# Expert transposes moved between recurrence steps, and weight folding split over three stages, in a vision-tower kernel

### What does this kernel compute?

```python
x = einsum('bsi,hi->bsh', layernorm(h), in_W) + in_b
for l in range(2):
    bx = einsum('bsh,gh->bsg', x, B_W[l]) + B_b[l]
    dx = einsum('bsh,gh->bsg', x, D_W[l]) + D_b[l]
    hs = scan(lambda s, b: tanh(s @ A_W[l].T + b), 0, bx)
    x  = layernorm(x + hs @ C_W[l].T + C_b[l] + dx) * ln_w[l] + ln_b[l]
h = h + einsum('bsh,oh->bso', x, out_W) + out_b
...
for l in range(2):                       # routed network, 16 experts
    shared = t @ Ws[l].T + bs[l]
    routed = t @ Wr[l, route].T + br[l, route]
    t = relu(shared + routed + t)
```

### What does the change do?

The expert transposes leave attention's drain and stand between the second recurrence's main steps, one a step from step 2 to step 33. VectorE copies and adds the shared weights in one operation. For this TensorE's main pass of the second recurrence is written out instead of looped. The folding is cut in parts: two of its four groups of matrices in attention's drain, the sum and product that the first recurrence needs in the first two slots of the norm, all else between the warm steps 1 to 14 of the first recurrence, which waits for `done` only ahead of its main steps.

```diff
@@ both_layers, TensorE
             N.tensor(pe)
-            pe.wait_ge(N.folding.done, 1)
+            pe.wait_ge(F.first_done, 1)
             pe.wait_ge(N.log, N.GROUPS)
             for k in range(WARM):
                 R0.warm_step(pe, k, R0.cleared, R0.summed, R0.stepped)
+                F.beside(pe, k, (N.evicted, TILES))
+            pe.wait_ge(F.done, 1)
...
-            R1.main_pass(pe, R1.summed, R1.stepped, WARM)
+            for k in range(COLS):
+                R1.main_step(pe, k)
+                E.turn(pe, k)
@@ both_layers, VectorE
             N.vector(dve)
-            prepare_experts(m, dve)
+            prepare_route(m, dve)
+            F.keep_second(dve)
             X.vector(dve, R0, R1)
+            E.vector(dve)
@@ attention, TensorE and VectorE
-                        turn_experts(range(3))
+                        pe.wait_ge(S.shifted, GROUPS_T * TILES)
+                        F.turn_first(pe)
...
-                if kind == "drain":
-                    turn_experts(range(3, len(fours)))
...
-                        for g, (l, e) in enumerate(fours):
-                            dve.wait_ge(S.turned, g + 1)
-                            dve.tensor_copy(m.experts[:, l, e:e + 4, 0:HID],
-                                            m.bank[g % 3].rearrange("p (n c) -> p n c", c=128)).then_inc(S.added, 1)
+                        F.keep_first(dve)
@@ FirstNorm.tensor, each slot
-                self.folding.multiply(pe, s)
+                self.folding.product_first(pe, s)
@@ new functions
+    def turn_first(self, pe):
+        m = self.m
+        pe.wait_ge(m.rest_in, m.n_rest)
+        pe.matmul(m.bank[2][:, 0:64], m.rows, self.ident[0:64, 0:64], start=True, stop=True).then_inc(self.small, 1)
+        for g, bank in zip(self.FIRST, m.bank):          # FIRST = (1, 2)
+            for n in range(4):
+                last = self.multiply(pe, g, n, bank)
+            last.then_inc(self.turned, 1)
+    def product_first(self, pe, s):
+        if s == 0:
+            pe.wait_ge(self.weights, 2)
+            product_sums(m, pe, m.bank[2], (D_B0,)).then_inc(self.small, 1)
+        if s == 1:
+            pe.matmul(m.bank[0][:, 0:128], m.wt[:, W_IN, :], m.wt[:, W_B0, :], start=True, stop=True).then_inc(self.small, 1)
+    def beside(self, pe, k, free):
+        if k == 1:
+            pe.wait_ge(*free)
+        if 1 <= k <= 2:
+            for n in range(2 * k - 2, 2 * k):
+                last = self.multiply(pe, self.SECOND[0], n, m.bank[4])
+            ...
+        if 3 <= k <= 6:
+            last = self.multiply(pe, self.SECOND[1], k - 3, m.bank[5])
+            ...
+        if 10 <= k <= 13:
+            if k == 10:
+                pe.wait_ge(self.weights, 4)
+            last = product_sums(m, pe, m.bank[4], ((D_C0, D_C1, D_B1, D_OUT)[k - 10],))
+            ...
+        if k == 14:
+            pe.matmul(m.bank[5][:, 0:128], m.wt[:, W_IN, :], m.wt[:, W_D0, :], start=True, stop=True).then_inc(self.small, 1)
+    def turn(self, pe, k):                               # class Experts
+        g, n = (k - 2) // 4, (k - 2) % 4
+        if within(g, len(self.fours)):
+            l, e = self.fours[g]
+            if n == 0:
+                at_least(pe, self.added, g - 1)
+                pe.wait_ge(m.experts_in[l], 32)
+            last = pe.transpose(m.bank[4 + g % 2][:, 128 * n:128 * n + 128], m.experts[:, l, e + n, 0:HID],
+                                m.const[:, C_IDENT:C_IDENT + 128])
+            if n == 3:
+                last.then_inc(self.turned, 1)
+    def vector(self, dve):
+        for g, (l, e) in enumerate(self.fours):
+            ...
+            dve.wait_ge(self.turned, g + 1)
+            dve.tensor_tensor(m.experts[:, l, e:e + 4, 0:HID], m.bank[4 + g % 2].rearrange("p (n c) -> p n c", c=128),
+                              m.wt[:, W_S0 + l, :].unsqueeze(1).broadcast_to([128, 4, 128]), m.ALU.add)\
+                .then_inc(self.added, 1)
```

More of the change, by code:

```diff
@@ L158, in program @@
         prepare(m, buffers)
-        window_attention(m, buffers)
-        both_layers(m)
+        folding = Folding(m)
+        window_attention(m, buffers, folding)
+        both_layers(m, folding)
         last_mix(m)
@@ L332 @@
 class Folding:
+    FIRST, SECOND = (1, 2), (0, 3)
     def __init__(self, m):
@@ L339, in __init__ @@
             (sem("rest_" + n) for n in ("turned", "weights", "small", "small_out"))
-        self.done = sem("rest_done")
+        self.first_done, self.done = sem("rest_first_done"), sem("rest_done")
         ident, cent = (m.const[:, c:c + 128] for c in (C_IDENT, C_CENT128))
@@ L347, in __init__ @@
         self.jobs, self.ident = jobs, ident
[L348 to L357, removed]
-        if s == 0:
[L359 to L376, removed]
-                last.then_inc(self.turned, 1)
[L378 to L394, removed]
-            dve.wait_ge(self.turned, g + 1)
[L396 to L412, removed]
@@ L415, in prepare_experts, with multiply, keep @@
-def prepare_experts(m, dve):
+        self.second_b0 = m.big1[:, 7 * 4 * CHUNKS:7 * 4 * CHUNKS + 128]
+    def multiply(self, pe, g, n, bank):
+        w, mv, plus = self.jobs[4 * g + n]
+        dst = bank[:, 128 * n:128 * n + 128]
+        if mv is self.ident and not plus:
+            return pe.transpose(dst, w, self.ident)
+        last = pe.matmul(dst, w, mv, start=True, stop=not plus)
+        return pe.matmul(dst, self.ident, mv, start=False, stop=True) if plus else last
+    def keep(self, dve, g, bank):
+        at = W_FIN0 + 4 * g
+        dve.tensor_copy(self.m.wt[:, at:at + 4, :].rearrange("p n c -> p (n c)"), bank[:, :]).then_inc(self.weights, 1)
@@ new lines, in turn_first, with keep_first @@
+    def turn_first(self, pe):
[6 more added lines that the diff above has]
+            last.then_inc(self.turned, 1)
+    def keep_first(self, dve):
+        m = self.m
+        dve.wait_ge(self.small, 1)
+        dve.tensor_copy(m.vec[:, :], m.bank[2][:, 0:64]).then_inc(self.small_out, 1)
+        for n, (g, bank) in enumerate(zip(self.FIRST, m.bank)):
+            dve.wait_ge(self.turned, n + 1)
+            self.keep(dve, g, bank)
@@ new lines, in product_first, with keep_product @@
+    def product_first(self, pe, s):
+        m = self.m
+        if s == 0:
+            pe.wait_ge(self.weights, 2)
+            product_sums(m, pe, m.bank[2], (D_B0,)).then_inc(self.small, 1)
+        if s == 1:
+            pe.matmul(m.bank[0][:, 0:128], m.wt[:, W_IN, :], m.wt[:, W_B0, :], start=True, stop=True).then_inc(self.small, 1)
+    def keep_product(self, dve, s):
+        m = self.m
+        if s == 1:
+            dve.wait_ge(self.small, 2)
+            dve.tensor_copy(m.dvec[:, D_B0:D_B0 + 1], m.bank[2][:, D_B0:D_B0 + 1])
+        if s == 2:
+            dve.wait_ge(self.small, 3)
+            for p, slot in enumerate((m.wt[:, W_B0, :], self.second_b0)):
+                half, other = slice(64 * p, 64 * p + 64), slice(64 * (1 - p), 64 * (1 - p) + 64)
+                dve.tensor_copy(slot[half, :], m.bank[0][half, 0:128])
+                last = dve.memset(slot[other, :], 0.0)
+            last.then_inc(self.first_done, 1)
@@ new lines, in beside @@
+    def beside(self, pe, k, free):
+        m = self.m
+        if k == 1:
[3 more added lines that the diff above has]
+                last = self.multiply(pe, self.SECOND[0], n, m.bank[4])
+            if k == 2:
+                last.then_inc(self.turned, 1)
+        if 3 <= k <= 6:
+            last = self.multiply(pe, self.SECOND[1], k - 3, m.bank[5])
+            if k == 6:
+                last.then_inc(self.turned, 1)
[3 more added lines that the diff above has]
+            last = product_sums(m, pe, m.bank[4], ((D_C0, D_C1, D_B1, D_OUT)[k - 10],))
+            if k == 13:
+                last.then_inc(self.small, 1)
+        if k == 14:
+            pe.matmul(m.bank[5][:, 0:128], m.wt[:, W_IN, :], m.wt[:, W_D0, :], start=True, stop=True).then_inc(self.small, 1)
@@ new lines, in keep_second @@
+    def keep_second(self, dve):
+        m = self.m
+        for n, g in enumerate(self.SECOND):
+            dve.wait_ge(self.turned, 3 + n)
+            self.keep(dve, g, m.bank[4 + n])
+        dve.wait_ge(self.small, 4)
+        dve.tensor_copy(m.dvec[:, D_C0:D_OUT + 1], m.bank[4][:, D_C0:D_OUT + 1])
+        dve.wait_ge(self.small, 5)
+        dve.tensor_copy(m.wt[:, W_D0, :], m.bank[5][:, 0:128])
+        for slot, scale in ((W_B1, V_LW0), (W_D1, V_LW0), (W_OUT0, V_LW1), (W_OUT1, V_LW1)):
+            last = dve.tensor_scalar(m.wt[:, slot, :], m.wt[:, slot, :], m.vec[:, scale:scale + 1], None, m.ALU.mult)
+        last.then_inc(self.done, 1)
@@ new lines, with __init__ @@
+class Experts:
+    def __init__(self, m):
+        self.m = m
+        self.turned, self.added = m.sem("experts_turned"), m.sem("experts_added")
+        self.fours = [(l, e) for l in range(LAYERS) for e in range(0, EXPERTS, 4)]
+    def turn(self, pe, k):
+        m = self.m
```

(55 more changed lines are left out.)

### What did one profiled run look like?

One profiled execution on the slowest core, in us unless ns is written; L12 is line 12 of the kernel. 1 busy time (PEld: TensorE's weight loads), 2 busy tenths in 40 slices (PEclk: granted clock), 3 DMA queues, 4 the chain that ended last, 5 costly groups with the idle time before them and its releaser, 6 DMA issues. The chain is left out here.

```text
span 771.0 us, 23143 instructions
## 1 busy us (share of the span) xinstructions
PE 712.3 (92%) x8977; PEld 477.6 (62%) x8977; DVE 460.3 (60%) x748; ACT 446.7 (58%) x857; POOL 264.8 (34%) x284
## 2 busy tenths in 40 slices
PE   5599999999987989999999889997999799899997
PEld 3466666666654569777776878885555233466664
DVE  3589999999997470257758700001788645255555
ACT  2367777777764457443432556664788667444442
POOL 2988888989850252000000000000000077222220
PEclk9899999999999999999999999998999899799999
DMA  3022213331100460022352300000000000011111
GB/s 91 15 82 78 85 42 102 102 100 49 41 17 1 82 135 21 1 58 58 73 89 87 87 12 0 0 0 1 0 1 0 1 0 0 1 42 42 42 42 54
DMA packets 55062, 33.44 MB, mean 43 GB/s; under 512 B 25066, under 2 KB 51288, under 8 KB 55000
## 3 DMA queue, kind: packets, MB, share of 16 engines
q1 hardware_dynamic: 52086, 31.72, 15.9%
q10 hardware_dynamic: 2914, 0.84, 0.5%
HBM read 20.49 MB, written 4.72 MB: 33 GB/s over the span
## 5 line engine op out<-in xcount | busy, mean ns | idle before, releaser
L1557 ACT ACTIVATE big<-bank,dvec 128x128 f32 x256 | 94.0, 368 | 94.7 <-PE bank L1493 86.2
L1499 PE MATMUL bank<-big,wt 128*128 128x128 f32 (+1 forms) x704 | 137.0, 277 | 0.8 <-ACT wt L1119 0.8
L966 POOL CAST halves<-big 128x512 fp32r<-128x512 f32 x16 | 9.8, 611 | 328.7 <-ACT big L955 328.6
L1499 PEld LDWEIGHTS bank<-big,wt 128*128 128x128 f32 x704 | 107.7, 194 | 1.0 <-issue 0.9
L1493 PE MATMUL bank<-big,wt 128*128 128x128 f32 (+1 forms) x504 | 106.7, 294 | 0.4
L1493 PEld LDWEIGHTS bank<-big,wt 128*128 128x128 f32 x504 | 78.9, 192 | 36.1 <-issue 30.8
L770 ACT ACTIVATE big<-bank 128x1024 f32<-128x1024 f32 x64 | 65.6, 1025 | 40.9 <-PE bank L601 40.9
L700 DVE TENSOR_REDUCE big<-bank 128x16 f32<-128x1024 f32 x64 | 77.9, 1218 | 8.9 <-PE bank L588 8.6
L588 PE MATMUL bank<-big 32*64 32x256 f32 x1024 | 71.2, 393 | 11.8 <-POOL big L817 7.4
L703 DVE TENSOR_TENSOR big<-bank,big 128x1024 f32<-128x1024 f32 x64 | 78.3, 1224 | 3.9
L1750 PEld LDWEIGHTS bank<-big 128*128 128x128 f32 x256 | 47.2, 194 | 32.0 <-ACT big L1777 13.7
(11 more groups left out here) (169 smaller groups left out, 1323.5 us busy)
## 6 DMA issues: line engine op xcount, KB each, us to landing
big<-spread_mix SPq DMA_DIRECT2D x16, 512.0 KB, 5.9
big<-big SPq DMA_DIRECT2D x56, 128.0 KB, 2.0
big<-in_x SPq DMA_DIRECT2D x32, 128.0 KB, 2.4
big<-spread_in SPq DMA_DIRECT2D x16, 256.0 KB, 5.8
out<-big SPq DMA_DIRECT2D x32, 128.0 KB, 1.7
experts<-in_L_ffn_Wr SPq DMA_DIRECT2D x4, 512.0 KB, 4.2
const<-in_consts ACTq DMA_DIRECT2D x1, 450.0 KB, 4.3
spread_in<-wt ACTq DMA_DIRECT2D x8, 32.0 KB, 4.2
```

Of the source, the lines that this page charges most:

```text
L1499: pe.matmul(self.bank[g][par], self.w_b[g], x, start=True, stop=False)
L1557: act.activation(self.state_at(k, g), self.bank[g][par], self.m.ACT.Tanh, bias=self.bias).then_inc(ready[g], 1)
```

### How fast was the old version?

| | |
|---|---|
| median of three runs | 772.9 us |
| profiled execution, its own time | 772.77 us |
| its span | 771.0 us |
| TensorE busy | 712.3 us (92%) |
| VectorE busy | 460.3 us (60%) |
| ScalarE busy | 446.7 us (58%) |
| GpSimd busy | 264.8 us (34%) |
| granted TensorE clock, mean | 0.975 of full |

### What did the forecast say?

Bounds: block ends, and TensorE and ScalarE in turn. Terms -6.3 + 4.3 - 4.8 + 2.5 = -4.3 us, with 1.5 us more counted from the spread transfers, gave 767.1 us, between 762.5 and 771.0.

### What happened to the run time?

New time over old: 0.9951, so close to no change.

The changed kernel took 771.3 us (median of 20 runs, 767.9 to 773.6) where the kernel before took 775.0 us (20 runs beside them, 772.3 to 778.5): a ratio of 0.9951, with a 95% interval of 0.9938 to 0.9964, so 2.8 to 4.8 us faster. The median of the three runs that stand ahead of the prediction (772.9 us) lies at the low end of what the kernel before does, and so does its profiled execution (772.8 us).

A forecast was written before the change was run, and what follows sets the result against it.

The forecast's parts named there:

- the sum: Over the whole change: start -6.3, work between warm steps +4.3, unrolling -4.8, transposes +2.5, together -4.3 us.
- a share of a further gain: At the first recurrence's start: up to 4.4 us more if the spread transfers also come forward, 1.5 us of it counted.
- The prediction's term, 4.8 us: Second recurrence's main pass: unrolling TensorE's loop gains 0.08 us over some 60 steps, 4.8 us.
- 0.08 us a step: Second recurrence's main pass: gain per step from unrolling, beside quoted steps of 1.15 us looped and 1.05 us unrolled.
- priced at 2.5 us: Second recurrence's main pass: 32 expert transposes at 0.12 us each, partly hidden behind tanh, cost 2.5 us.
- priced at 4.3 us: First recurrence's warm steps: about 4 transposes and 19 products, near 4.9 us, with little slack; 4.3 us taken back.
- forecast to come 6.3 us earlier: First recurrence's start: first tanh near 275.5 instead of 281.81 us, 6.3 us gained, the block's 3.0 included.
- moves by the 3 us of the block alone: Fourth pair on GpSimd, paced by the spread transfers: starts at 272.4 us instead of 275.40.
- The chain that the prediction named: Before the first tanh, from the fourth pair's start: 1.25 us for one tile, 0.4 to send, 1.3 for tanh's table.

### Why the prediction missed its range, step by step

The forecast was 767.1 us, 5.8 us below the 772.9 us known then, of which 4.3 us came from the sum and 1.5 from a share of a further gain. Measured were 771.3 us and a gain of 3.6 us, with the kernel before at 775.0 us in the runs beside it. The direction was right; the time fell 0.3 us outside the range of 762.5 to 771.0. The first runs of the kernel before were low by 2.1 us: counted from 775.0 us the same sum gives 769.2 us, and the range moved with it, 764.6 to 773.1, holds the result. But its terms did not come out, and errors in them cancel: the start of the first recurrence gained far less than forecast, the transposes cost nothing, and a stretch grew that the sum left out. From the last store of h in attention to the comparison at the second recurrence's end the traces show 285.8 us before, 286.2 and 284.3 us in two traces of the change, where the forecast has 5.8 us less. The rest of the timed gain lies outside that stretch or in runs without a trace, and no experiment says where. That the gain came within 2.2 us of the forecast is in part luck.

**The main cause of the gain is the loop written out.** The second recurrence's main pass on TensorE was a loop of four steps; with that pass alone written out in the kernel before, the time fell by 0.84% (0.54 to 1.15), more than with the whole change (0.49%, 0.36 to 0.62). The prediction's term, 4.8 us, is what the traces show: 73.13 us before, 68.35 with the loop alone written out. That term was right. Its 0.08 us a step is not the 0.10 that the two steps it quotes differ by, 1.15 and 1.05, and the prediction gives no reason; four looped steps in a row, with tanh's that start at 463.94 and then at 468.45 us, take 1.13 us each, and that bears the 0.08 out. The clock is no rival here: both passes start at 0.50 of it for some 3.5 us, and run at 1.00 behind that.

**The transposes were priced at 2.5 us and cost nothing.** This term of the sum was mis-sized. With the 32 transposes between the steps the main pass took 68.32 and 68.36 us, without them 68.35. A main step is 1.05 us, and TensorE's four products start 0.22 us apart where nothing holds them, 0.88 together, which leaves 0.17 us a step for one transpose of 0.12.

**The work between the warm steps was priced at 4.3 us, and that is near its cost.** The warm pass went from 23.0 us to 28.7 and 27.1 in two traces of the change, and to 24.0 when this work alone was put back beside the norm; the 28.7 has some 3.7 us at half clock in it, the 27.1 next to none, so 4.1 us is the better measure. (The prediction leaves out one product of this work, at warm step 14.) A warm step differs from a main step. Here is the timeline of ScalarE in the warm pass of the changed kernel: a step with one folded matrix in it (two products), one with a sum (three products), and then the last steps, with nothing added.

```profile
285.13 0.81 ACT L1613 ACTIVATE ring<-bank,dvec 128x128 f32<-128x128 f32 x2 [0.53 <-PE bank L1539]
...
293.55 0.81 ACT L1613 ACTIVATE ring<-bank,dvec 128x128 f32<-128x128 f32 x2 [0.75 <-PE bank L1539]
...
299.14 3.65 ACT L1613 ACTIVATE ring<-bank,dvec 128x128 f32<-128x128 f32 x8 [0.30 <-PE bank L1539]
302.99 3.21 ACT L1613 ACTIVATE ring<-bank,dvec 128x128 f32<-128x128 f32 x7 [0.20 <-PE bank L1539]
```

Four free steps take 302.99 - 299.14 = 3.85 us, 0.96 each; a step with two more products takes 0.81 + 0.53 = 1.34, a step with three more 1.56. TensorE sets the warm step, so what is put there is paid.

**The start was forecast to come 6.3 us earlier (7.8 with the share added) and came 1.8 us earlier in one trace of the change and 3.5 in the other.** This is the step that failed, at the sentence that the fourth pair on GpSimd "moves by the 3 us of the block alone". (GpSimd multiplies the inverse deviations into eight pairs of tiles.) The block did close 3.0 us earlier: the table load that follows it started 3.96 us after the last store of h before, 0.96 after. The chain that the prediction named was also there: the last send of ScalarE waits for the first tile of the fourth pair, then comes tanh's table. The first tanh came 6.4 us after the start of the fourth pair before the change and 3.1 and 3.0 after it, so the 3.3 us that taking TensorE's work out of the norm should give are there. With the wait of the last four sends taken away alone (eight semaphores instead of four) the first tanh came 33.2 us after the last store of h instead of 37.3 and 35.6, and the kernel took 767.1 us, ratio 0.9882. But the fourth pair did not come earlier at all: it began 32.7 us after the last store of h before the change, 34.2 and 32.6 us in two traces of the change. The 3 us were lost on the way.

- The clock. With the experts' transposes gone TensorE had 2.1 us without work before attention's last projection and 1.0 us after it up to the norm (before the change 2.4 us, then the last experts' transposes until 245.3 us, then 1.4 us), and the norm's first products ran at 0.50 of the clock (1.2 GHz) from 244 to 248 us, where the kernel before had 1.00 there. The norm's first six products took 5.46 us instead of 2.81. All five traces of kernels without the experts' transposes or a filler in that drain show 0.50 at the norm's start. With transposes of a constant in that drain the clock was 1.00, the block closed 2.3 us earlier than before the change, the fourth pair began 30.5 us after the last store of h, 2.2 us earlier than before the change, and the first tanh came after 33.5 us. So at full clock the pair does move with the block. The experts' transposes did not always keep the clock up: with the loop alone written out, where attention is as before, it fell near 243 us after the same 2.4 us gap, the last 20 transposes took 3.82 us at 0.50 instead of 2.69, and from 246 us the clock was 1.00 again. There the transposes took the slow stretch in place of the norm. The Trainium skill, "TensorE: Matmul & The Clock Gate", section "Part 4: PE-mode transpose", says that the full clock does not engage for transposes; here a drain that was filled with float32 transposes was followed by full clock, in three traces, so the measurement decides against it for this case.
- The transfers. The first pair's send could be read back 1.6 us after its issue (252.21 to 253.85 us). The second pair's was issued at 255.56 us and SyncE read it back only from 261.89 us, after the first pair's 512 KB had landed (GpSimd starts on it at 260.42). The kernel before has such a wait too, 5.0 us (256.46 to 261.46, with GpSimd's start at 261.34), against 6.3 in both traces of the change and 5.1 with the drain filled; so it can account for 1.3 us at most. The Trainium skill, "DMA: Bandwidth & Descriptors", section "Queues, rings and completion order", says that a transfer's semaphore increment lands only after every earlier write from the same DMA engine, across its queues; the waits of this small write, 5.0 to 6.3 us, agree with it. Why it was longer after the change, and why the fourth pair lies 1.6 us apart in the two traces of the change, no run here shows.

**What the split of the folding is worth.** Taking the folding out of the norm was meant in the prediction to free TensorE for the start. After the change TensorE no longer led there: with the part of the folding from between the warm steps put back beside the norm, last store of h to first tanh stayed at 36.7 us (37.3 and 35.6 without), while the warm pass lost 3 to 5 us of length. That kernel took 767.4 us where the whole change took 771.8 in the same rounds. So the whole change is a gain of about 0.84% by the loop, little more by the experts' move (ratio 0.9900 with loop and experts against 0.9916 with the loop alone, inside the intervals), and a loss by folding between the warm steps of 0.7%, by the kernel that puts it back (0.9893 against 0.9964); the experts' move alone beside the whole change gives 0.5%.

**Left open.** The stretch from the first recurrence's comparison to the end of the second warm pass grew from 28.05 to between 29.3 and 29.5 us in every kernel with the experts moved, and was 28.4 us with the loop alone written out; the granted clock from 420 to 440 us was 0.91 in the former, and 1.00 in the latter and in the kernel before. That is 1.0 to 1.5 us that the prediction did not have. Why the clock falls there was not tried. The first main pass took 121.4 and 121.5 us in two of the traces (the change's second, and the one without the wait of the sends) and 120.3 to 120.4 in all others; no run says why.

### What carries over to other kernels?

Before work is moved beside a dependent chain, compare TensorE's own time in a step with the step's length at that very place: 0.17 us of gap hid a transpose of 0.12 in each main step, while the warm steps, 0.09 us shorter, charged some 0.2 us for each product. When a stage has left the engine that led it, find the next leader (here a wait before a DMA send, worth 2.4 to 4 us at the next start) before more is moved out of the stage. A loop over steps of a microsecond, with addresses from registers, is worth writing out by itself first, and timed by itself, as its gain can hide a loss beside it. A forecast needs its base from more than three runs when these spread by 2.5 us and the gain is 4.

### What did the runs show of the hardware?

With the same products and the same tanh's (ScalarE stayed in a loop), 64 main steps took 73.1 us with TensorE in a loop with addresses from its register, and 68.4 us written out with constant addresses: 1.14 and 1.07 us a step on the mean. The runs don't tell the addresses from the branches of the loop.

An earlier block end does not pass down the line whole. With 3.0 us less of drain the next stage's first products ran at 1.2 GHz, six of them in 5.46 us instead of 2.81, and GpSimd's fourth pair began no earlier against the last store of h (32.7 us before; 34.2 and 32.6 after). With the experts' move alone 0.8 of the 3.0 us arrived at the first tanh.

The granted clock also fell where the record has TensorE busy without a break. In the kernel before TensorE was busy in all of the time from 248 to 276 us, and the clock was 0.91, 0.50 and 0.74 in the three windows of 2 us from 270 us; with the loop alone written out it was 0.83, 0.50 and 0.82 in the three from 272 us. In both the fall came behind the same piece of folding, 26 matmul records of sums with one moving column each, in some 3 us. With the experts' move alone the same piece stood there and the clock stayed at 1.00: from the first to the third pair of the norm's 512-column products behind those sums it took 3.32 us (270.04 to 273.36), where the kernel before took 4.86 (270.76 to 275.62). So some 1.5 us of the norm's length before the change were clock. What decides whether it falls was not tried.
